# 4-bit rounding in a transformer kernel: scalar forms on VectorE become two-operand ones, and ScalarE takes an absolute value in place of a bit mask

## Chip, core and metric

The kernel runs on one core of a Trainium2 chip. The metric is the device time of one execution in microseconds (us); lower is better. TensorE does the matrix products, VectorE, ScalarE and GpSimd the elementwise work. The profile calls them PE (with PEld for weight loads), DVE, ACT and POOL.

## What is computed

The input is 32 x 256 tokens of 128 features. Two layers follow each other, each with attention and a feed-forward part added to the input. The change touches only the feed-forward part of layer 0, in which every operand of a matrix product is first rounded to 4-bit values in blocks of 16:

```python
_GRID = [0.0, 0.5, 1.0, 1.5, 2.0, 3.0, 4.0, 6.0]
_MID = [0.25, 0.75, 1.25, 1.75, 2.5, 3.5, 5.0]
def fp4_quant_dequant(x):                    # blocks of 16 along the last dim
    scale = max(max|xb| / 6.0, 1e-12)
    xn = xb / scale
    return _GRID[searchsorted(_MID, |xn|)] * sign(xn) * scale
gate = fp4_linear(x, w_gate)                 # both operands rounded, 128 -> 352
y = fp4_linear(x, w_up)
h = silu(gate) * y
return fp4_linear(h, w_down)                 # 352 -> 128
```

Here x is the layer norm of the tokens. Layer 1 (16-head attention and a mixture of 8 experts) is not touched.

## The kernel before

The program is a row of blocks; each ends before the next begins. The block of the change (the feed-forward block from here on) begins about 210 us into the execution and ends about 538 us into it. It handles the tokens in 32 batches of 256 (b), two tiles of 128 tokens side by side in the free dimension. Two batches form a pair (i, 16 in all). All engines run the same loop over pairs in their own instruction streams and meet at semaphores.

Per batch: TensorE multiplies the rounded tokens by the gate and up weights (`gate_up`, line 836), ScalarE applies silu to the gate half (`silu`, line 783), VectorE multiplies by the up half straight from PSUM (`hidden`, line 655, 128x704 elements), and the product `f_hq` is rounded. TensorE transposes it (line 847), ScalarE copies the transpose out (`copy_hqT`, lines 790 and 791), TensorE multiplies by the down weights (line 859), and VectorE adds the result to x and takes layer-norm statistics (`add_ffn`, lines 687 and 691). Per pair: ScalarE normalises the four token tiles that come two pairs later (`norm`, line 760, `f_xn`, 128x512), these are rounded as well, ScalarE normalises the attention result (line 769) and GpSimd scales, shifts and adds it (`residual`, lines 729, 731 and 734).

The rounding is split over two engines. VectorE does `fp4_part`: the block maximum (line 596), the scale (597, one column per block: 128x32 for tokens, 128x44 for hidden values), its reciprocal (598), the scaled values (599), their exponent by a bit mask (601), the exponent raised to at least 1 and multiplied by 1.5 * 2^22 (602), and the addition of that number (603), which drops the low bits. GpSimd does `fp4_finish`: it subtracts the number again (608) and multiplies by the scale (610). Within a step each instruction of VectorE waits for the one before. In the first batch of a pair the tokens (`f_x...`) and the hidden values (`f_q...`) go through the steps side by side; in the second there are hidden values alone. So VectorE's order is: hidden, add_ffn, rounding of both (the even half), then hidden, add_ffn, rounding of hidden values (the odd half).

Of the kernel before, what the change touches and what calls it, by code (L numbers as in the profile page):

```python
# [6 lines left out]
I32 = mybir.dt.int32  # L7
U32 = mybir.dt.uint32
ALU = mybir.AluOpType
# [3 lines left out]
P = 128  # L13
# [27 lines left out]
def build(nc, h, w_lr_t, att, wf_t, ln_gamma, ln_beta, w_gate_up, w_down, w_qkv_t, qk_bias, v_bias,  # L41
# [14 lines left out]
    with ctx:  # L56
# [533 lines left out]
        def fp4_part(dve, src, cols, amax, scale, inv, t1, t2):  # L590
# [15 lines left out]
        def fp4_finish(pool, n, dst, cols, t1, t2, scale, sub, quant):  # L606
# [22 lines left out]
        with nc.Block() as block:  # L629
            @block.vector  # L630
            def _(dve):
# [3 lines left out]
                def quantize_x(p):  # L635
                    return fp4_part(dve, xn[:, :], 2 * S, xa[:, :], xs[:, :], xi[:, :], x1[:, :], x2[:, :])

                def quantize_h(j):
                    return fp4_part(dve, hq[j][:, :], HB, qa[j][:, :], qs[j][:, :], qi[j][:, :], q1[j][:, :], q2[j][:, :])

                def tokens_alone(p):
                    dve.wait_ge(fx_norm, p + 1)
                    if p:
                        dve.wait_ge(fx_quant, p)
                    steps = quantize_x(p)
                    for f in steps[:-1]:
                        ffn.mark(f())
                        own()
                    steps[-1]().then_inc(fx_added, 1)
# [8 lines left out]
                def quantize(b, j, p=None):  # L658
# [7 lines left out]
                    xsteps = quantize_x(p) if p is not None else []  # L666
                    hsteps = quantize_h(j)
                    for i, f in enumerate(hsteps):
# [3 lines left out]
                        if xsteps:  # L672
                            g = xsteps[i]()
                            if last:
                                g.then_inc(fx_added, 1)
# [3 lines left out]
                        if last:  # L679
                            g.then_inc(fh_added, 1)  # L680
                        else:
                            ffn.mark(g)

# [1092 lines left out]
```

## Time and profile before

| | |
|---|---|
| time, median of 3 runs | 1953.91 us (1953.1 to 1955.56) |
| the profiled execution's own time | 1954.75 us |
| its span in the profile | 1952.9 us |
| mean granted TensorE clock | 0.888 of full speed |
| busy over the span | PE 1472.4, DVE 1340.8, POOL 981.6, ACT 879.3 us |
| busy from 300 to 400 us | PE 63.63, DVE 92.93, POOL 65.56, ACT 34.17 us |

Busy times of engines overlap and don't add up to the span. The last row lies wholly in the feed-forward block. An instruction's duration in the timeline runs from the moment it could be issued to its end, so time spent waiting inside the engine is part of it; two instructions of one engine without a dependency overlap a little.

### The profile page before, as it was taken

How to read it: one execution, taken by the hardware profiler on the slowest of the kernel's cores; microseconds unless marked ns; L12 is line 12 of the kernel's file. 1: busy time of each engine (PE TensorE's matmuls, PEld its weight loads, DVE VectorE, ACT ScalarE, POOL GpSimd, SP SyncE). 2: the span in 40 equal slices, each digit the busy share in tenths (PEclk: the TensorE clock that was granted, in tenths of full speed). 3: DMA queues.
4: the chain of work that ended last, by engine and by line, in shares of the span. 5: the costliest groups of instructions: out<-in, count | busy, mean ns of one | idle time of the engine just before them, and what ended most of it. 6: DMA issues, size and time to landing. Idle time of an engine off the chain costs nothing.

```text
span 1952.9 us, 39264 instructions
## 1 busy us (share of the span) xinstructions
PE 1472.4 (75%) x9869; PEld 1049.2 (54%) x9870; DVE 1340.8 (69%) x4228; ACT 879.3 (45%) x1801; POOL 981.6 (50%) x1373
## 2 busy tenths in 40 slices
PE   2547466656672377599999999999999999997664
PEld 1436344444472245366666666666666666665443
DVE  7889799999847355366666666666666666665665
ACT  1431342424231378544444454444444444445664
POOL 1433366666600777644444444444444444446776
PEclk9778787878755699899999999999999999998877
DMA  3000000000030344322332223322223322234454
GB/s 107 0 0 0 1 0 0 0 0 0 1 139 0 79 89 94 76 42 50 53 53 45 44 40 55 53 47 46 40 52 52 51 46 42 48 52 68 102 111 97
DMA packets 105270, 91.44 MB, mean 47 GB/s; under 512 B 13392, under 2 KB 92048, under 8 KB 104832
## 3 DMA queue, kind: packets, MB, share of 16 engines
q1 hardware_dynamic: 92192, 64.15, 19.0%
q0 software_dynamic: 13024, 26.70, 5.2%
q8 instruction: 19, 0.31, 0.1%
q14 instruction: 35, 0.29, 0.1%
HBM read 55.60 MB, written 35.19 MB: 46 GB/s over the span
## 4 chain that ended last, share of the span: by engine, by line
PE 38%; POOL 9%; DVE 8%; issue 8%; DMA 3%; DVEq 1%; ACT 0%; POOLq 0%; ACTq 0%
PE bank L1329 13%; POOL moe_x_rows L1692 6%; PE bank L1352 5%; PE bank L1360 5%; PE bank L1339 5%; PE bank L1391 4%; PE bank L1334 3%; DVE sc L1619 3%; DMA wum<-moe_y_rows,back 2%; DVE hh L1547 2%; POOL wgm L1716 1%; DVE qk L1514 1%; POOL wum L1716 1%; PE bank L1319 1%; PE bank L1379 1%
## 5 line engine op out<-in xcount | busy, mean ns | idle before, releaser
L1619 DVE CUSTOM_DVE_ANT_0 sc<-bank,decay 128x256 f32<-128x256 f32 x1024 | 392.3, 421 | 381.9 <-PE bank L1391 365.6
L1672 POOL TENSOR_SCALAR sc<-sc,rmx 128x256 f32<-128x256 f32 x736 | 358.8, 498 | 452.0 <-DVE rmx L1619 449.1
L1460 ACT ACTIVATE pt<-bank 128x512 f32<-128x512 f32 x512 | 304.3, 594 | 246.0 <-PE bank L1352 231.6
L1352 PE MATMUL bank<-ident,sc 128*128 128x128 f32 x2048 | 321.7, 280 | 12.7 <-ACT sc L1467 12.5
L1352 PEld LDWEIGHTS bank<-ident,sc 128*128 128x128 f32 x2048 | 247.4, 144 | 32.4 <-ACT sc L1467 24.4
L1391 PE MATMUL bank<-kst,qst 96*128 96x256 bf16 x1024 | 203.2, 280 | 39.0 <-DMA kst<-qk_parts 34.7
L836 PE MATMUL bank<-wgu,f_xqT 128*128 128x352 f32 x256 | 116.3, 614 | 86.0 <-DVE f_hq L655 85.5
L1391 PEld LDWEIGHTS bank<-kst,qst 96*128 96x128 bf16 x1024 | 98.3, 100 | 148.3 <-issue 107.9
L1451 ACT ACTIVATE hh<-bank 128x512 f32<-128x512 f32 x138 | 82.7, 599 | 208.4 <-PE bank L1329 208.4
L1360 PE MATMUL bank<-pt,va 128*32 128x256 f32 x2048 | 143.6, 400 | 39.7 <-DVE qk L1514 26.4
L1329 PE MATMUL bank<-wgm,yx 128*128 x276 | 151.7, 631 | 15.3 <-DVE yx L1555 6.2
L1467 ACT ACTIVATE sc<-sc,rmx 128x256 f32<-128x256 f32 x288 | 130.1, 500 | 72.6 <-DVE rmx L1619 71.2
L1339 PE MATMUL bank<-wdm,hT 128*128 x1104 | 149.8, 279 | 0.0
L1692 POOL DMA_INDIRECT moe_x_rows<-y,slot x128 | 125.9, 983 | 41.7 <-issue 41.7
L1329 PE MATMUL bank<-wum,yx 128*128 x276 | 141.4, 594 | 0.0
L1339 PEld LDWEIGHTS bank<-wdm,hT 128*128 128x128 f32 x1104 | 133.9, 191 | 11.8 <-issue 9.5
L836 PEld LDWEIGHTS bank<-wgu,f_xqT 128*128 128x128 f32 x256 | 62.2, 255 | 123.7 <-issue 109.9
L1249 POOL DMA_DIRECT2D xr<-moe_x_rows x143 | 82.7, 578 | 62.3 <-issue 60.4
L783 ACT ACTIVATE f_sg<-bank 128x704 f32<-128x704 f32 x32 | 24.3, 758 | 194.4 <-PE bank L836 194.4
L1360 PEld LDWEIGHTS bank<-pt,va 128*32 128x32 f32 x2048 | 55.3, 112 | 88.3 <-ACT pt L1460 29.2
L1549 DVE SCALAR_TENSOR_TENSOR hh<-hh,bank 128x512 f32<-128x512 f32 x138 | 94.8, 687 | 4.8
L1547 DVE SCALAR_TENSOR_TENSOR hh<-hh,bank 128x512 f32<-128x512 f32 x138 | 94.2, 683 | 0.0
(257 smaller groups left out, 2759.5 us busy)
## 6 DMA issues: line engine op xcount, KB each, us to landing
qk_parts<-qkp SPq DMA_DIRECT2D x33, 384.0 KB
qst<-qk_parts SPq DMA_DIRECT2D x198, 64.0 KB
kst<-qk_parts SPq DMA_DIRECT2D x198, 64.0 KB
xr<-moe_x_rows POOLq DMA_DIRECT2D x143, 64.0 KB, 2.1
moe_y_rows<-yx SPq DMA_DIRECT2D x138, 64.0 KB, 4.1
out_dram<-x SPq DMA_DIRECT2D x4, 896.0 KB
wgm<-in_w_gate_t_dram SPq DMA_DIRECT2D x1, 2048.0 KB, 9.3
wum<-in_w_up_t_dram SPq DMA_DIRECT2D x1, 2048.0 KB, 14.9
```

The lines of the kernel that those rows point to most:

```text
L836: mm = pe.matmul(bank[2 * g + k][:, 0:FI], xqT[j][:, k * P:(k + 1) * P], wgu[:, g * FI:(g + 1) * FI], start=True, stop=True)
L1329: mm = pe.matmul(b[:, :], yx[(i - 2) % TPB][:, D:2 * D], w[:, bass.ds(col, HID)], start=True, stop=True)
L1339: mm = pe.matmul(G_BANK[:, 0:D], hT[:, c * P:(c + 1) * P], wdm[:, bass.ds(col + c * D, D)], start=(c == 0), stop=(c == HC - 1))
L1352: mm = pe.transpose(T_BANK[u % 2][:, c * S + i * P:c * S + (i + 1) * P], sc[u % 4][:, i * S + c * P:i * S + (c + 1) * P], ident[:, :])
L1360: mm = pe.matmul(misc[i * VW:(i + 1) * VW, 0:S], va[j][:, (c * H1 + g * HG + i) * VW:(c * H1 + g * HG + i + 1) * VW], pt[(g % 2) * HG + i] ...
L1391: mm = pe.matmul(S_BANK[s % 2][:, i * S:(i + 1) * S], qst[j][:, s * S + i * P:s * S + (i + 1) * P], kst[j][:, s * S:(s + 1) * S], start=Tr ...
L1460: act.activation(pt[u % (2 * HG)][:, :], T_BANK[u % 2][:, :], ACT.Exp, scale=-1.0).then_inc(exped, 1)
L1467: ins = act.activation(sc[s % 4][:, i * S:(i + 1) * S], sc[s % 4][:, i * S:(i + 1) * S], ACT.Identity, scale=-1.0, bias=rmx[:, q:q + 1])
L1547: dve.scalar_tensor_tensor(hh[:, :], hh[:, :], 1.0, g_bank(i, j)[:, :], ALU.add, ALU.mult).then_inc(h_half, 1)
L1619: ins = dve.tensor_tensor_reduce(sc[s % 4][:, i * S:(i + 1) * S], S_BANK[s % 2][:, i * S:(i + 1) * S], decay[:, i * S:(i + 1) * S], 1.0, - ...
L1672: ins = pool.tensor_scalar(sc[s % 4][:, i * S:(i + 1) * S], sc[s % 4][:, i * S:(i + 1) * S], -1.0, rmx[:, q:q + 1], ALU.mult, ALU.add)
L1692: pool.indirect_dma_start(x_rows[:, :], bass.IndirectOffsetOnAxis(ap=s[:, t:t + 1], axis=0), y[:, t * D:(t + 1) * D], None).then_inc(scatt ...
```

## The change

The rounding is cut in three. VectorE first does `fp4_scaling`: maximum, times 1/6 (as a two-operand instruction with a constant tile read broadcast), maximum with the floor (another one), reciprocal, scaled values. ScalarE then takes `Abs` of the scaled values times 2^22 - 4, in the place of the mask, and VectorE does `round_up`: one raise to at least 1.5 * 2^22, and the addition. GpSimd computes the scale itself, in a small instruction between its two large ones. `add_ffn` now stands between scaling and raise. ScalarE's `size_x` stands behind the normalisation of the attention result and `size_h` at the head of each batch's step, ahead of silu for the next batch.

```diff
+        sixth, floor = sb0("f_sixth", [P, 1]), sb0("f_floor", [P, 1])
+        SHRUNK = (1.0 + 2.0 ** -22) / 6.0
+        GROWN, HALVES = 2.0 ** 22 - 4.0, 1.5 * 2.0 ** 22
...
                 lambda: dve.tensor_reduce(amax, s3, X, ALU.max, apply_absolute_value=True),
-                lambda: dve.tensor_scalar(scale, amax, 1.0 / 6.0, 1e-12, ALU.mult, ALU.max),
-                lambda: dve.reciprocal(inv, scale),
-                lambda: dve.scalar_tensor_tensor(a3, s3, 1.0 - 2.0 ** -22, inv.unsqueeze(2).broadcast_to((P, nblk, BLK)),
-                                                 ALU.mult, ALU.mult),
-                lambda: dve.tensor_scalar(t2.bitcast(I32), t1.bitcast(I32), 0x7F800000, None, ALU.bitwise_and),
-                lambda: dve.tensor_scalar(t2, t2, 1.0, 1.5 * 2.0 ** 22, ALU.max, ALU.mult),
-                lambda: dve.tensor_tensor(t1, t1, t2, ALU.add),
+                lambda: dve.tensor_tensor(inv, amax, sixth[:, 0:1].broadcast_to((P, nblk)), ALU.mult),
+                lambda: dve.tensor_tensor(inv, inv, floor[:, 0:1].broadcast_to((P, nblk)), ALU.max),
+                lambda: dve.reciprocal(inv, inv),
+                lambda: dve.tensor_tensor(a3, s3, inv.unsqueeze(2).broadcast_to((P, nblk, BLK)), ALU.mult),
...
             pool.tensor_tensor(t1, t1, t2, ALU.subtract).then_inc(sub, 1)
-            pool.wait_ge(sub, n + 1)
+            pool.tensor_scalar(scale, amax, 1.0 / 6.0, 1e-12, ALU.mult, ALU.max).then_inc(sub, 1)
+            pool.wait_ge(sub, n * 2 + 2)
...
+                def round_up(b, j, p=None):
+
+                    if p is not None:
+                        dve.wait_ge(x_sized, p + 1)
+                        ffn.mark(dve.tensor_scalar(x2[:, :], x2[:, :], HALVES, None, ALU.max))
+                    dve.wait_ge(h_sized, b + 1)
+                    ffn.mark(dve.tensor_scalar(q2[j][:, :], q2[j][:, :], HALVES, None, ALU.max))
+                    own()
+                    if p is not None:
+                        dve.tensor_tensor(x1[:, :], x1[:, :], x2[:, :], ALU.add).then_inc(fx_added, 1)
+                    dve.tensor_tensor(q1[j][:, :], q1[j][:, :], q2[j][:, :], ALU.add).then_inc(fh_added, 1)
...
                     hidden(i * 2, 0)
+                    scale(i * 2, 0, p)
                     if at_least(i, 1):
                         add_ffn(i * 2 - 2, i - 1)
-                    quantize(i * 2, 0, i + 2 if at_most(i, NP - 3) else None)
+                    round_up(i * 2, 0, p)
                     hidden(i * 2 + 1, 1)
+                    scale(i * 2 + 1, 1)
                     if at_least(i, 1):
                         add_ffn(i * 2 - 1, i - 1)
-                    quantize(i * 2 + 1, 1)
+                    round_up(i * 2 + 1, 1)
...
+                def size_h(b, j):
+                    act.wait_ge(h_scaled, b + 1)
+                    if at_least(b, 2):
+                        act.wait_ge(fh_quant, b - 1)
+                    act.activation(q2[j][:, :], q1[j][:, :], ACT.Abs, scale=GROWN).then_inc(h_sized, 1)
```

VectorE's stream, in the feed-forward block right behind its loop, in a half pair without tokens. The number behind a tile's name is its buffer. First before:

```order
L655 TENSOR_TENSOR f_hq0<-f_sg0,bank 128x704
L687 TENSOR_TENSOR x<-x,bank 128x256
L691 BN_STATS stats<-x 128x6 x2
L596 TENSOR_REDUCE f_qa0<-f_hq0 128x44
L597 TENSOR_SCALAR f_qs0<-f_qa0 128x44
L598 RECIPROCAL f_qi0<-f_qs0 128x44
L599 SCALAR_TENSOR_TENSOR f_q10<-f_hq0,f_qi0 128x704
L601 TENSOR_SCALAR f_q20<-f_q10 128x704
L602 TENSOR_SCALAR f_q20<-f_q20 128x704
L603 TENSOR_TENSOR f_q10<-f_q10,f_q20 128x704
```

Now the same place in the changed kernel:

```order
L656 TENSOR_TENSOR f_hq0<-f_sg0,bank 128x704
L602 TENSOR_REDUCE f_qa0<-f_hq0 128x44
L603 TENSOR_TENSOR f_qi0<-f_qa0,f_sixth 128x44
L604 TENSOR_TENSOR f_qi0<-f_qi0,f_floor 128x44
L605 RECIPROCAL f_qi0<-f_qi0 128x44
L606 TENSOR_TENSOR f_q10<-f_hq0,f_qi0 128x704
L700 TENSOR_TENSOR x<-x,bank 128x256
L704 BN_STATS stats<-x 128x6 x2
L691 TENSOR_SCALAR f_q20<-f_q20 128x704
L695 TENSOR_TENSOR f_q10<-f_q10,f_q20 128x704
```

The addition and the statistics moved from ahead of the block maximum to behind the scaled values; one small instruction came in, one 128x704 instruction went out.

ScalarE's stream for the same pair, before (the attention result, then silu, the two copies of the transpose and the copy of the turned tokens):

```order
L769 ACTIVATE f_ly<-y,f_mr2,rstd2 128x128 x4
L783 ACTIVATE f_sg1<-bank 128x704
L790 ACTIVATE f_hqT1<-bank 128x2x256
L791 ACTIVATE f_hqT1<-bank 96x2x128
L777 ACTIVATE f_xqT1<-bank 128x256
L783 ACTIVATE f_sg0<-bank 128x704
```

And now:

```order
L787 ACTIVATE f_ly<-y,f_mr2,rstd2 128x128 x4
L801 ACTIVATE f_q20<-f_q10 128x704
L813 ACTIVATE f_sg1<-bank 128x704
L820 ACTIVATE f_hqT1<-bank 128x2x256
L821 ACTIVATE f_hqT1<-bank 96x2x128
L807 ACTIVATE f_xqT1<-bank 128x256
L801 ACTIVATE f_q20<-f_q10 128x704
L813 ACTIVATE f_sg0<-bank 128x704
```

Each step begins with the absolute value of the scaled hidden values, which everything behind it on ScalarE now stands behind. The number of table loads in ScalarE's stream is the same in both programs.

## Rows read from the trace of the kernel before

**Rows 1.** Busy us (and count) of PE, PEld, DVE, ACT, POOL in a stretch; PE clock; DMA.

```profile
300.00:400.00 100.00, 63.63 (x283) 44.15 (x283) 92.93 (x148) 34.17 (x80) 65.56 (x47) 0.81 0.00 0
```

**Rows 2.** One tile's instructions, 240 to 530 us: ns min/median/max, first and last start.

```profile
L599 DVE SCALAR_TENSOR_TENSOR f_q<-f_hq,f_qi x30: 893/1676/1956, 239.8 to 522.7; 128x704 f32<-128x704 f32 x30
L603 DVE TENSOR_TENSOR f_q<-f_q x30: 883/892/893, 243.8 to 526.3; 128x704 f32<-128x704 f32 x30
...
L608 POOL TENSOR_TENSOR f_x<-f_x x13: 1755/1757/1765, 256.3 to 493.0; 128x512 f32<-128x512 f32 x13
```

**Rows 3.** Timeline of an odd half: start us, duration us, engine, instruction.

```profile
355.11 1.76 POOL L608 TENSOR_TENSOR f_x<-f_x 128x512 f32<-128x512 f32 x1 [3.44 <-DVE f_x L603]
355.66 0.88 DVE L655 TENSOR_TENSOR f_hq<-f_sg,bank 128x704 f32<-128x704 f32 x1
...
356.95 1.06 POOL L610 TENSOR_TENSOR f_xq<-f_x,f_xs 128x512 f32<-128x512 f32 x1
...
357.57 0.87 DVE L596 TENSOR_REDUCE f_qa<-f_hq 128x44 f32<-128x704 f32 x1
357.97 1.67 POOL L608 TENSOR_TENSOR f_q<-f_q 128x704 f32<-128x704 f32 x1
...
358.47 1.20 DVE L597 TENSOR_SCALAR f_qs<-f_qa 128x44 f32<-128x44 f32 x1
...
359.71 1.39 POOL L610 TENSOR_TENSOR f_hq<-f_q,f_qs 128x704 f32<-128x704 f32 x1
...
360.17 1.67 DVE L599 SCALAR_TENSOR_TENSOR f_q<-f_hq,f_qi 128x704 f32<-128x704 f32 x1
...
363.81 0.88 DVE L655 TENSOR_TENSOR f_hq<-f_sg,bank 128x704 f32<-128x704 f32 x1
```

**Rows 4.** Timeline of the even half just before it.

```profile
343.79 0.88 DVE L655 TENSOR_TENSOR f_hq<-f_sg,bank 128x704 f32<-128x704 f32 x1
...
344.11 1.65 ACT L760 ACTIVATE f_xn<-x,f_mr,rstd 128x128 f32 x4
...
347.37 1.28 POOL L729 TENSOR_TENSOR f_ly<-f_ly,gamma 128x512 f32<-128x512 f32 x1 [0.27 <-ACT f_ly L769]
...
348.73 1.26 POOL L731 TENSOR_TENSOR f_ly<-f_ly,beta 128x512 f32<-128x512 f32 x1
...
349.49 1.05 DVE L599 SCALAR_TENSOR_TENSOR f_x<-f_xn,f_xi 128x512 f32<-128x512 f32 x1
...
350.19 1.49 POOL L734 TENSOR_TENSOR x<-x,f_ly 128x512 f32 x1 [0.19 <-POOL f_ly L731]
350.47 1.96 DVE L599 SCALAR_TENSOR_TENSOR f_q<-f_hq,f_qi 128x704 f32<-128x704 f32 x1
```

**Rows 5.** Single lines of the kernel, whole span: ns min/median/max, first and last start.

```profile
L597 DVE TENSOR_SCALAR f_qs<-f_qa x32: 171/670/1282, 228.7 to 529.7; 128x44 f32<-128x44 f32 x32
L608 POOL TENSOR_TENSOR f_x<-f_x x16: 1266/1757/1852, 215.9 to 493.0; 128x512 f32<-128x512 f32 x16
L1672 POOL TENSOR_SCALAR sc<-sc,rmx x736: 471/482/750, 828.2 to 1774.3; 128x256 f32<-128x256 f32 x184
```

**Rows 6.** Timeline at 960 us, in layer 1.

```profile
960.26 0.69 DVE L1565 TENSOR_TENSOR qk<-qk,qkp 128x512 f32<-128x512 f32 x1
...
960.55 1.21 POOL L1672 TENSOR_SCALAR sc<-sc,rmx 128x256 f32<-128x256 f32 x2 [0.90 <-DVE rmx L1619]
```

**Rows 7.** As rows 5, each line alone: small forms, and ScalarE reading SBUF.

```profile
L123 DVE TENSOR_TENSOR ln_a<-stats x3: 269/270/270, 31.8 to 543.6; 128x64 f32<-128x64 f32 x3
...
L951 POOL IOTA part_i<- x1: 129/129/129, 546.4 to 546.4; 128x1 int32 x1
...
L472 ACT ACTIVATE e_all<-srm x1: 630/630/630, 139.7 to 139.7; 128x512 f32<-128x512 f32 x1
```

**Rows 8.** Groups by line and shape, 300 to 400 us: count, busy us, mean ns, idle before.

```profile
L601 DVE TENSOR_SCALAR f_q<-f_q 128x704 int32<-128x704 int32 x10 | 5.2, 523 | 0.2
L598 DVE RECIPROCAL f_qi<-f_qs 128x44 f32<-128x44 f32 x11 | 4.4, 402 | 0.2
```

More of the change, by code:

```diff
@@ L588, in build, with fp4_scaling @@
         ffn = Count(sem("f_dve"))
-        def fp4_part(dve, src, cols, amax, scale, inv, t1, t2):
+        sixth, floor = sb0("f_sixth", [P, 1]), sb0("f_floor", [P, 1])
+        x_scaled, x_sized = sem("f_x_scaled"), sem("f_x_sized")
+        h_scaled, h_sized = sem("f_h_scaled"), sem("f_h_sized")
+        SHRUNK = (1.0 + 2.0 ** -22) / 6.0
+        GROWN, HALVES = 2.0 ** 22 - 4.0, 1.5 * 2.0 ** 22
+        def fp4_scaling(dve, src, cols, amax, inv, t1):
             nblk = cols // BLK
@@ L644, in tokens_alone @@
                         dve.wait_ge(fx_quant, p)
[L645 to L649, printed above, removed]
+                    for i, f in enumerate(fp4_scaling(dve, xn[:, :], 2 * S, xa[:, :], xi[:, :], x1[:, :])):
+                        if i:
+                            own()
+                        (f().then_inc(x_scaled, 1) if i == 4 else ffn.mark(f()))
+                    dve.wait_ge(x_sized, p + 1)
+                    ffn.mark(dve.tensor_scalar(x2[:, :], x2[:, :], HALVES, None, ALU.max))
+                    own()
+                    dve.tensor_tensor(x1[:, :], x1[:, :], x2[:, :], ALU.add).then_inc(fx_added, 1)
                 def hidden(b, j):
@@ L656, in hidden, with scale @@
                                       up, ALU.mult).then_inc(hidden_ready, 1)
-                def quantize(b, j, p=None):
+                def scale(b, j, p=None):
                     if p is not None:
@@ L665, in quantize @@
                     dve.wait_ge(hidden_ready, b + 1)
-                    xsteps = quantize_x(p) if p is not None else []
-                    hsteps = quantize_h(j)
+                    xsteps = fp4_scaling(dve, xn[:, :], 2 * S, xa[:, :], xi[:, :], x1[:, :]) if p is not None else []
+                    hsteps = fp4_scaling(dve, hq[j][:, :], HB, qa[j][:, :], qi[j][:, :], q1[j][:, :])
                     for i, f in enumerate(hsteps):
@@ L694, in body @@
                     if not isinstance(i, int):
[L695 removed]
+                        ffn.enter(i - 1, 5 * 3 + 4, NP - 3)
+                    p = i + 2 if at_most(i, NP - 3) else None
                     hidden(i * 2, 0)
+                    scale(i * 2, 0, p)
                     if at_least(i, 1):
                         add_ffn(i * 2 - 2, i - 1)
[L699 removed]
+                    round_up(i * 2, 0, p)
                     hidden(i * 2 + 1, 1)
+                    scale(i * 2 + 1, 1)
                     if at_least(i, 1):
                         add_ffn(i * 2 - 1, i - 1)
[L703 removed]
+                    round_up(i * 2 + 1, 1)
                     if not isinstance(i, int):
                         ffn.leave()
+                ffn.mark(dve.memset(sixth[:, :], SHRUNK))
+                ffn.mark(dve.memset(floor[:, :], 1e-12))
                 ffn.mark(dve.scalar_tensor_tensor(mr[:, :], mean[:, :], -1.0, rstd[:, :], ALU.mult, ALU.mult))
@@ L771, in attention, with size_x @@
                     ins.then_inc(ly_ready, 1)
+                def size_x(p):
+                    act.wait_ge(x_scaled, p + 1)
+                    if at_least(p, 1):
+                        act.wait_ge(fx_quant, p)
+                    act.activation(x2[:, :], x1[:, :], ACT.Abs, scale=GROWN).then_inc(x_sized, 1)
+                def size_h(b, j):
[3 more added lines that the diff above has]
+                    act.activation(q2[j][:, :], q1[j][:, :], ACT.Abs, scale=GROWN).then_inc(h_sized, 1)
                 def copy_xqT(b, j):
@@ L810, in _ @@
                 norm(0)
+                size_x(0)
                 norm(1)
+                size_x(1)
                 copy_xqT(0, 0)
```

22 lines of the change are left out of this document (12 added, 10 removed).

## The prediction

> **What bounds the kernel now.** I read the busy shares by stretch first, then the groups and single tiles of the feed-forward block, and then its timeline, instruction by instruction, for one pair of batches. The busy shares show that from 300 to 400 us VectorE is busy for 92.93 us of 100, with GpSimd at 65.56 and ScalarE at 34.17 [rows 1]. So VectorE sets the pace, and only this block is touched. A pair takes 19.73 us: GpSimd's subtraction for the tokens starts at 256.3 the first and at 493.0 the 13th time, and 236.7 / 12 = 19.73 [rows 2].
>
> But much of VectorE's busy time is waiting inside an instruction. The small scale instruction takes 0.17 us at best and 1.28 at worst [rows 5]. The one in the timeline starts at 358.47 and ends at 359.67; GpSimd's subtraction ends at 359.64 [rows 3]. So it stood until GpSimd was done and then needed 0.03 us. The scaled values take 0.89 at best and 1.96 at worst [rows 2]; the one at 360.17 ends 0.74 after GpSimd's multiplication ends at 361.10 [rows 3], and the two at 349.49 and 350.47 end 0.55 and 0.75 us after the two GpSimd instructions that were under way [rows 4]. I take from this: an instruction held up this way ends its own duration less 0.14 us after the other engine's. It goes the other way too: the token subtraction needs 1.27 us at best and 1.76 in the loop [rows 5], where it starts on VectorE's addition for the tokens while the one for the hidden values is still running [rows 3].
>
> **Do two-operand instructions stand in this queue?** The change replaces the small scalar form by two plain two-operand forms. Whether those also wait for GpSimd decides the sum. The addition that held up GpSimd's subtraction is itself such a form, with both operands in SBUF. In layer 1 another one, 0.69 us long from 960.26, overlaps two GpSimd instructions that take 1.21 together [rows 6], against 2 x 0.48 as usual [rows 5]. So they take what GpSimd needs. That they wait for GpSimd in their turn no row shows, since none of them ever began behind it (the addition's durations are 883 to 893 ns) [rows 2]; but the scaled-value form, which also reads two tensors, does. I take it that they wait. On the page "SBUF — State Buffer", section "Who interferes with whom", the Trainium skill says the same and speaks against this change: a VectorE instruction with two SBUF inputs contends with a GpSimd instruction that reads SBUF, whoever comes first having the shared port for its whole length. By that rule the sum is the one below; if only scalar forms took the port, it would be that of the second rival.
>
> **The edits.** Out of VectorE's stream go, per rounding, a mask (0.52 us for hidden values, about 0.4 for tokens) [rows 8], and the scale instruction (0.17 when it isn't held). In come two small two-operand ones. Their bounds are 0.17, the scalar form's best [rows 5], and 0.27 for 64 columns [rows 7]; I take 0.20, as 44 is fewer than 64. The raise stays at 0.52. ScalarE gets an absolute value: 0.63 us for 512 columns from SBUF [rows 7], between 0.63 and 0.63 x 704/512 = 0.87 for 704; I take 0.80. GpSimd gets a small scalar form between its two: at least 0.13, the shortest instruction it has [rows 7], and at most 0.48 for 256 columns [rows 5]. I take 0.20, since 44 columns are nearer to the first. And add_ffn, which takes 1.03 us from hidden's end at 356.54 to the maximum at 357.57 [rows 3], moves from ahead of the maximum to behind the scaled values, where it covers the absolute value.
>
> **The odd half, laid out.** Time runs from hidden's start. Before, GpSimd's token multiplication ends at 2.35, its hidden subtraction at 3.98, its hidden multiplication at 5.44; the scaled values end at 6.18; mask, raise and addition bring the next hidden to 8.15 [rows 3]. After: hidden ends at 0.88, the maximum at 1.78. GpSimd runs 0.14 later per small instruction, since that starts just before the subtraction ends and the multiplication then waits for it: token multiplication to 2.49, hidden subtraction 2.45 to 4.12, multiplication 4.34 to 5.73. The first small instruction is ready at 1.81, is held to 2.49 and ends at 2.55. The second is ready at 2.58, finds the subtraction under way and ends at 4.18. Reciprocal (0.43 [rows 8]) to 4.64. Scaled values: held to 5.73, ended at 6.47. So the 1.03 us gained ahead is all spent waiting; this point hangs on GpSimd in both kernels and comes 0.29 later. Behind it stand add_ffn (to 7.51), the raise (to 8.03; the absolute value is done by about 7.5) and the addition (to 8.95), and the next hidden starts at 8.87. That is 0.72 more: + 0.29 + 1.03 - 0.55 for the mask, with rounding.
>
> **The even half.** Before, 11.87 us in this pair [rows 3, 4], and 19.73 - 8.15 = 11.58 as the mean. After: the token maximum can't start before ScalarE's norm, which ends 1.97 after hidden starts [rows 4]; before, add_ffn ran in that time, now VectorE idles about 1.2 us. Both maxima are done by about 3.6. GpSimd's three residual instructions follow each other from 3.58 [rows 4]. The first small one for the tokens gets in ahead, the one for the hidden values is held to 4.85, the token floor to 6.2, the other ends at 6.4. Both reciprocals take about 0.75, to 7.1. GpSimd's last one runs to about 7.66, so the token values end at 8.21 (+ 0.55) and the hidden ones at 9.0, against 8.64 before [rows 4]. Then add_ffn to 10.05, two raises to 10.9, two additions, and the next hidden at 12.4. That is 0.8 above the mean.
>
> **Sum.** 8.87 + 12.4 = 21.27 a pair against 19.73, + 1.54. It holds for the 13 pairs with tokens: + 20.0. At the start two token roundings run alone: each gets one small instruction more, and an absolute value with two hand-overs (about 0.85) for a mask (0.4), + 0.65 each, + 1.3. The last pairs have no tokens and wait less; I take off 1. Together + 20.3 on the profiled execution's 1954.75 us, whose time is 0.84 above the median of the runs, so the median becomes 1974. Bounds: 0.1 us more for GpSimd's small instruction, three a pair, costs up to 0.3 a pair or 4 us, so its 0.48 gives + 11 and its 0.13 gives - 3; the small two-operand ones at 0.17 or 0.27 give - 1 or + 2.5. Since the first bound lies mostly above, I say 1975. The other engines keep a little slack: silu for the next even half is done at about 8.25, 0.6 before hidden needs it.
>
> **The rivals.** (1) The small two-operand ones aren't held, the large ones are. Odd half: reciprocal done at 2.7, scaled values held to 4.12 and ended at 4.86, add_ffn to 5.9, but now GpSimd's multiplication, itself held up, runs to about 6.3 and the raise stands until 6.7; next hidden at about 7.6. Even half: 11.9 to 12.7, depending on which of the three residual instructions the two large ones meet. That is 19.5 to 20.4 a pair, 3 us less to 9 more in all: 1951 to 1963. For it speaks that a small instruction may fit into the gap of 0.07 to 0.2 us between two GpSimd instructions; against it that the small scalar form is seen held for over a microsecond. (2) On the other side: two-operand instructions take no part in the queue at all, only the raise does. Then the odd half is VectorE's own work: 1.78 + 0.4 + 0.43 + 0.89, add_ffn 1.03, raise 0.52, addition 0.89 = about 6.1; the even half about 10.3, as the norm still ends at 1.97. 16.4 against 19.73 over 13 pairs is - 43: 1911. It decides if the small ones show 0.2 us while GpSimd is busy; the held-up GpSimd instructions [rows 5, 6] speak against it. (3) The absolute value is late: it is behind up to three other instructions of ScalarE. In the odd half it has 1.03 us of add_ffn to hide in and needs 0.8 with hand-over; were it 0.87 and each hand-over 0.2, VectorE would wait about 0.25 a half, + 6 in all: 1981.
>
> **Chances.** The forecast with (3) 0.72; (1) 0.14, of which 0.05 is no change, 0.04 faster and 0.05 slower; (2) 0.14. A measurement of this kernel tells about 0.2% (4 us) from no change. Faster 0.18, same 0.05, slower 0.77. The range leaves out (2) and little else: from 1950, the low end of (1), to 1988, the forecast with GpSimd's small instruction at its bound and a little of (3).
>
> **What would show it.** In the changed profile: the multiplication by the constant tile and the floor instruction at 0.2 us and 1.3 to 1.6 us in turn, above all the floor of the odd half at about 1.6; the scaled values still at 1.1 to 1.9; VectorE idle for about 1 us before the token maximum, released by ScalarE's norm; GpSimd's small instruction near 0.2; token subtractions 21.2 us apart. If the small ones all take 0.2 us, (1) or (2) holds. I would be wrong if GpSimd's three residual instructions came at another time against the even half's chain, so that fewer of the steps meet one, or if the queue lets VectorE in ahead of GpSimd where both are ready within a few hundredths of a microsecond.

## The result and the profile after

The changed kernel takes 1981.61 us (median of 4 runs, 1980.92 to 1983.84); the kernel before took 1954.47 us in runs beside it (1953.1 to 1955.56). The ratio is 1.0141, with a 95% interval of 1.0124 to 1.0159: 1.4% slower, 27.1 us. The forecast was 1975 with a range of 1950 to 1988. In the profiled execution (1980.92 us, span 1979.0, mean granted clock 0.887 of full speed as against 0.888) all the loss lies in the feed-forward block. From its first VectorE instruction to layer 1's first on GpSimd it took 336.3 us before (210.0 to 546.3) and takes 364.6 now (208.3 to 572.9). What stands ahead of it is 1.7 us shorter, and what follows takes 1406.1 us, against 1406.6 before. (The block's last statistics, in the kernel before, end at 543.6; the 538 us given above for its end was too early.)

One stretch of the block (columns as in [rows 1]):

```profile
300.00:400.00 100.00, 61.75 (x260) 46.55 (x261) 91.50 (x134) 39.78 (x89) 62.47 (x55) 0.80 0.00 0
```

VectorE's busy share hardly moved from [rows 1], 91.50 us of 100 after 92.93, though each pair now takes longer. ScalarE has more to do, GpSimd issues more instructions and is busy a smaller share. So VectorE's share stayed, while the work it does in the stretch fell (134 instructions for 148): what grew is waiting inside instructions.

Now single tiles, one after the other, from 240 to 550 us: the tokens' (`f_x`), the hidden values' (`f_q`), and the two small tiles with the reciprocals (columns as in [rows 2]):

```profile
L606 DVE TENSOR_TENSOR f_x<-f_xn,f_xi x13: 1011/1020/1137, 253.0 to 513.1; 128x512 f32<-128x512 f32 x13
L611 POOL TENSOR_TENSOR f_x<-f_x x13: 1759/1762/1766, 258.6 to 518.8; 128x512 f32<-128x512 f32 x13
```

```profile
L606 DVE TENSOR_TENSOR f_q<-f_hq,f_qi x30: 877/1951/2103, 242.7 to 547.2; 128x704 f32<-128x704 f32 x30
L801 ACT ACTIVATE f_q<-f_q x30: 789/790/792, 244.8 to 548.9; 128x704 f32<-128x704 f32 x30
```

```profile
L603 DVE TENSOR_TENSOR f_qi<-f_qa,f_sixth x30: 190/912/1315, 239.6 to 546.2; 128x44 f32<-128x44 f32 x30
L604 DVE TENSOR_TENSOR f_qi<-f_qi,f_floor x30: 189/235/1598, 240.6 to 546.5; 128x44 f32<-128x44 f32 x30
```

```profile
L603 DVE TENSOR_TENSOR f_xi<-f_xa,f_sixth x13: 286/429/442, 250.6 to 510.6; 128x32 f32<-128x32 f32 x13
L604 DVE TENSOR_TENSOR f_xi<-f_xi,f_floor x13: 1136/1144/1305, 251.0 to 511.1; 128x32 f32<-128x32 f32 x13
```

The token subtractions stand 260.2 / 12 = 21.68 us apart, against 19.73 in [rows 2]. The small two-operand instructions that the change brought in take 0.19 us at best and up to 1.60. GpSimd's new instruction (by its line, over the block):

```profile
L612 POOL TENSOR_SCALAR f_qs<-f_qa x32: 357/358/401, 242.2 to 561.8; 128x44 f32<-128x44 f32 x32
L612 POOL TENSOR_SCALAR f_xs<-f_xa x16: 317/318/348, 216.0 to 520.6; 128x32 f32<-128x32 f32 x16
```

It takes 0.32 us for the tokens and 0.36 for the hidden values, where the forecast took 0.20 for either. The odd half of one pair, to be laid beside [rows 3]:

```profile
346.12 1.76 POOL L611 TENSOR_TENSOR f_x<-f_x 128x512 f32<-128x512 f32 x1 [4.12 <-DVE f_x L694]
346.66 0.88 DVE L656 TENSOR_TENSOR f_hq<-f_sg,bank 128x704 f32<-128x704 f32 x1
...
347.96 0.32 POOL L612 TENSOR_SCALAR f_xs<-f_xa 128x32 f32<-128x32 f32 x1
348.36 1.06 POOL L614 TENSOR_TENSOR f_xq<-f_x,f_xs 128x512 f32<-128x512 f32 x1
...
348.57 0.91 DVE L603 TENSOR_TENSOR f_qi<-f_qa,f_sixth 128x44 f32<-128x44 f32 x1
349.38 1.67 POOL L611 TENSOR_TENSOR f_q<-f_q 128x704 f32<-128x704 f32 x1
349.51 1.59 DVE L604 TENSOR_TENSOR f_qi<-f_qi,f_floor 128x44 f32<-128x44 f32 x1
351.13 0.36 POOL L612 TENSOR_SCALAR f_qs<-f_qa 128x44 f32<-128x44 f32 x1
...
351.57 1.38 POOL L614 TENSOR_TENSOR f_hq<-f_q,f_qs 128x704 f32<-128x704 f32 x1
351.60 2.10 DVE L606 TENSOR_TENSOR f_q<-f_hq,f_qi 128x704 f32<-128x704 f32 x1
...
353.74 0.79 ACT L801 ACTIVATE f_q<-f_q 128x704 f32<-128x704 f32 x1 [7.82 <-DVE f_q L606]
...
354.73 0.51 DVE L691 TENSOR_SCALAR f_q<-f_q 128x704 f32<-128x704 f32 x1
```

Read VectorE's three held instructions against GpSimd's. The first small one ends at 349.48, when GpSimd's token multiplication (to 349.42) is over. The second ends at 351.10, 0.05 after the subtraction (351.05). The scaled values end at 353.70, 0.75 after the multiplication (352.95). Between GpSimd's subtraction and its multiplication there are now 0.48 us for the tokens (347.88 to 348.36) and 0.52 for the hidden values (351.05 to 351.57), where there were 0.08 and 0.07 [rows 3].

And the even half that follows it, to be laid beside [rows 4]:

```profile
356.08 0.88 DVE L656 TENSOR_TENSOR f_hq<-f_sg,bank 128x704 f32<-128x704 f32 x1
...
357.94 0.69 DVE L602 TENSOR_REDUCE f_xa<-f_xn 128x32 f32<-128x512 f32 x1 [0.98 <-ACT f_xn L778]
...
359.80 1.33 POOL L747 TENSOR_TENSOR f_ly<-f_ly,gamma 128x512 f32<-128x512 f32 x1
...
360.03 1.14 DVE L604 TENSOR_TENSOR f_xi<-f_xi,f_floor 128x32 f32<-128x32 f32 x1
...
361.20 1.26 POOL L749 TENSOR_TENSOR f_ly<-f_ly,beta 128x512 f32<-128x512 f32 x1
...
362.66 1.48 POOL L752 TENSOR_TENSOR x<-x,f_ly 128x512 f32 x1 [0.19 <-POOL f_ly L749]
362.94 1.95 DVE L606 TENSOR_TENSOR f_q<-f_hq,f_qi 128x704 f32<-128x704 f32 x1
...
368.20 0.88 DVE L656 TENSOR_TENSOR f_hq<-f_sg,bank 128x704 f32<-128x704 f32 x1
```

VectorE stands idle 0.98 us ahead of the token maximum until ScalarE's norm is done, and the token floor and the scaled values are each held behind one of the three residual instructions. The half lasts 12.12 us; the odd one lasted 356.08 - 346.66 = 9.42.

Not every even half runs like this one. Of the 13 that follow the first, 8 take 12.12 us and 5 take 12.45. In the longer ones the hidden values' first small instruction is held too (here in the half that starts at 334.21):

```profile
337.94 1.31 DVE L603 TENSOR_TENSOR f_qi<-f_qa,f_sixth 128x44 f32<-128x44 f32 x1
...
339.29 1.30 DVE L604 TENSOR_TENSOR f_xi<-f_xi,f_floor 128x32 f32<-128x32 f32 x1
```

GpSimd's first residual instruction starts at 337.93 there and VectorE is held behind it. In the half shown above the two start at 359.80 and 359.81, and VectorE's takes 0.19.

### The profile page after: what moved, and what is told of

The parts are those of the page before. It is cut to its first block, busy times and chain, and to the rows that moved or that the text cites. A ratio compares the mean times of both kernels' runs of the same rounds, so it can differ in the third digit from the quotient of the medians.

```text
span 1979.0 us, 39446 instructions
## 1 busy us (share of the span) xinstructions
PE 1479.9 (75%) x9869; PEld 1064.1 (54%) x9870; DVE 1358.2 (69%) x4230; ACT 907.3 (46%) x1849; POOL 991.8 (50%) x1421
## 4 chain that ended last, share of the span: by engine, by line
PE 38%; POOL 10%; DVE 8%; issue 8%; DMA 2%; DVEq 0%; ACT 0%; POOLq 0%; ACTq 0%
PE bank L1364 13%; POOL moe_x_rows L1727 6%; PE bank L1387 5%; PE bank L1395 5%; PE bank L1374 5%; PE bank L1426 3%; PE bank L1369 3%; DVE sc L1654 3%; DVE hh L1582 2%; DMA wum<-moe_y_rows,back 2%; POOL wgm L1751 2%; POOL wum L1751 2%; DVE qk L1549 1%; PE bank L1414 1%; PE bank L1354 1%
## 5 line engine op out<-in xcount | busy, mean ns | idle before, releaser
L894 PE MATMUL bank<-wdn,f_hqT 128*128 128x128 f32 (+1 forms) x384 | 77.9, 378 | 105.2 <-ACT f_hqT L821 105.2
L894 PEld LDWEIGHTS bank<-wdn,f_hqT 128*128 128x128 f32 (+1 forms) x384 | 69.4, 276 | 113.2 <-ACT f_hqT L821 113.2
L871 PE MATMUL bank<-wgu,f_xqT 128*128 128x352 f32 x256 | 104.7, 564 | 10.6 <-DVE f_hq L656 10.6
L1395 PEld LDWEIGHTS bank<-pt,va 128*32 128x32 f32 x2048 | 54.7, 110 | 86.2 <-ACT pt L1495 29.2
```

Of the source, the lines that this page charges most:

```text
L894: mm = pe.matmul(D_BANK[:, k * D:(k + 1) * D], hqT[j][0:m, o:o + P], wdn[0:m, c * D:(c + 1) * D], start=(c == 0), stop=(c == DC - 1))
L1395: mm = pe.matmul(misc[i * VW:(i + 1) * VW, 0:S], va[j][:, (c * H1 + g * HG + i) * VW:(c * H1 + g * HG + i + 1) * VW], pt[(g % 2) * HG + i] ...
```

## The experiments

Each block length below runs from VectorE's first instruction of the feed-forward block to layer 1's first on GpSimd, in the profiled execution, as above. A difference in us is that of the median from the kernel before in the same job (1954.5 to 1955.6).

### Each half of the change alone

`small_only` is the kernel before with the small two-operand forms and GpSimd's scale, but mask, two-operation raise and add_ffn as they were:

```diff
-                lambda: dve.tensor_scalar(scale, amax, 1.0 / 6.0, 1e-12, ALU.mult, ALU.max),
-                lambda: dve.reciprocal(inv, scale),
-                lambda: dve.scalar_tensor_tensor(a3, s3, 1.0 - 2.0 ** -22, inv...)
+                lambda: dve.tensor_tensor(inv, amax, sixth..., ALU.mult),
+                lambda: dve.tensor_tensor(inv, inv, floor..., ALU.max),
+                lambda: dve.reciprocal(inv, inv),
+                lambda: dve.tensor_tensor(a3, s3, inv..., ALU.mult),
...
             pool.tensor_tensor(t1, t1, t2, ALU.subtract).then_inc(sub, 1)
+            pool.tensor_scalar(scale, amax, 1.0 / 6.0, 1e-12, ALU.mult, ALU.max).then_inc(sub, 1)
```

> The kernel before with one part of the change alone: two small two-operand instructions in place of the scalar form, GpSimd computes the scale between its two large instructions; mask, raise and add_ffn stay as they were. Theory A (the small forms wait for GpSimd and GpSimd's extra instruction delays what VectorE waits for): nearly the whole loss stands here, a pair 1.2 to 1.4 us longer, 16 to 22 us more than before, about 1973. Rival B (the loss comes from the detour over ScalarE and from add_ffn's new place): within 5 us of before.

1983.72 us, ratio 1.0156 [1.0139, 1.0173], + 29.2. `abs_only` is the other half: the scale stays one scalar instruction on VectorE; the mask goes, ScalarE takes the absolute value, one raise, add_ffn moved.

```diff
-                lambda: dve.tensor_scalar(t2.bitcast(I32), t1.bitcast(I32), 0x7F800000, None, ALU.bitwise_and),
-                lambda: dve.tensor_scalar(t2, t2, 1.0, 1.5 * 2.0 ** 22, ALU.max, ALU.mult),
...
+                    act.activation(q2[j][:, :], q1[j][:, :], ACT.Abs, scale=GROWN).then_inc(h_sized, 1)
...
+                    ffn.mark(dve.tensor_scalar(q2[j][:, :], q2[j][:, :], HALVES, None, ALU.max))
```

> The kernel before with the other part alone: absolute value on ScalarE, one raise on VectorE, add_ffn between scaling and raise; the scale stays a scalar form on VectorE and GpSimd's stream is that of before. Theory A: the mask saved (0.52 and 0.43 us) is about what add_ffn costs behind the held scaled values; within 5 us of before. Rival B: most of the loss of 26 us is here, 15 us or more above before.

1951.23 us, 0.9985 [0.9975, 0.9995], - 3.3. The halves add up, + 29.2 - 3.3 = + 25.9 against + 27.1 measured together. So the whole loss comes with the small instructions and GpSimd's share, and the exchange of a mask for an absolute value gives back a little. In `small_only` one sees a held two-operand instruction without ScalarE's absolute value and with add_ffn in its old place (timeline, odd half, then its tile from 245 to 500 us):

```profile
347.08 1.67 POOL L611 TENSOR_TENSOR f_q<-f_q 128x704 f32<-128x704 f32 x1
...
347.18 1.63 DVE L600 TENSOR_TENSOR f_qi<-f_qa,f_sixth 128x44 f32<-128x44 f32 x1
```

```profile
L600 DVE TENSOR_TENSOR f_qi<-f_qa,f_sixth x24: 190/1450/1632, 250.3 to 496.8; 128x44 f32<-128x44 f32 x24
```

It starts 0.10 after GpSimd's subtraction and ends 0.06 after it. The scalar form of before was held at this place as well (1.20 in [rows 3]), so the hold by itself is not what this half lost. The odd half is 9.00 us for 8.15, which is what GpSimd's two small instructions delay, and the even half 12.37 for 11.55: there the small scalar forms were not held, and the two-operand ones are, up to 1.31. The loss was larger than the 16 to 22 expected. Its pairs are 21.38 us apart, 1.65 over before. In the profiled execution, 28.5 us longer, 12 such periods make + 19.9, the two ends of the block + 3.0 and + 4.0 (the first holds one more pair), the untouched layer 1 + 2.6, and what stands ahead of the block - 1.0. Why layer 1 took longer stays open. So does the last end, which grew by 0.8 in the changed kernel: the three halves behind the last tokens, from hidden to hidden, take 25.4 us before, 27.4 here and 23.4 in the changed kernel.

### GpSimd's small instruction

The changed kernel, with the scale computed by ScalarE (its copy with a factor of 1/6, without the floor of 1e-12) in place of GpSimd:

```diff
-            pool.tensor_scalar(scale, amax, 1.0 / 6.0, 1e-12, ALU.mult, ALU.max).then_inc(sub, 1)
...
+                    act.activation(qs[j][:, :], qa[j][:, :], ACT.Copy, scale=1.0 / 6.0).then_inc(h_scale, 1)
```

> The changed kernel, the scale computed by ScalarE (a copy times 1/6, which leaves out the floor of 1e-12) in place of GpSimd's small instruction. Theory A: GpSimd's token and hidden subtractions are followed at once by the multiplications; the point on which VectorE hangs comes 0.36 + 0.32 us earlier in the odd half and 0.36 earlier in the even one: 0.6 to 0.7 us a pair, 8 to 10 us less than the changed kernel, about 1972. Rival: GpSimd's instruction is hidden in its idle time (it is idle 35% of the block), no change against the changed kernel.

1970.44 us, 1.0084 [1.0068, 1.0101], + 16.0: 11 us less than the changed kernel. The gap on GpSimd is closed again (timeline, odd half):

```profile
344.61 1.67 POOL L612 TENSOR_TENSOR f_q<-f_q 128x704 f32<-128x704 f32 x1
344.74 1.59 DVE L605 TENSOR_TENSOR f_qi<-f_qi,f_floor 128x44 f32<-128x44 f32 x1
346.35 1.38 POOL L614 TENSOR_TENSOR f_hq<-f_q,f_qs 128x704 f32<-128x704 f32 x1
```

The multiplication starts 0.07 after the subtraction's end. The odd half lasts 8.56 us (hidden at 342.30 and 350.86) for 9.42, and the even half 12.11 (to 362.97) for 12.12. So the small instruction costs 0.86 an odd half, which is 0.40 + 0.45 as the two gaps said, and nothing against the even halves of 12.12 (the expectation had put 0.36 there); 14 x 0.86 = 12.

The small two-operand ones are still held (here 1.59). What that costs is seen against `abs_only`, which has one scalar instruction on VectorE for the scale, and the scaled values in a scalar form, and is otherwise the same but for ScalarE's copy. `scale_on_act` is 19.2 us slower. Its odd half is 8.56 us for 7.20, its even half 12.11 for 12.37; over the 14 pairs that makes 17.0 us, and the three halves behind them 2.0. The odd half of `abs_only` (timeline):

```profile
357.62 0.49 DVE L603 TENSOR_SCALAR f_qs<-f_qa 128x44 f32<-128x44 f32 x1
...
358.61 1.84 DVE L605 SCALAR_TENSOR_TENSOR f_q<-f_hq,f_qi 128x704 f32<-128x704 f32 x1
```

The one scalar form is held for GpSimd's token multiplication only (to 358.07), and the scaled values stand behind the subtraction (to 359.70). With two small forms, the second stands behind the subtraction, and the scaled values behind the multiplication that follows. So the second small instruction costs VectorE one more of GpSimd's turns. Of the 30.4 us between `abs_only` and the changed kernel, 19.2 are this and 11.2 GpSimd's small instruction.

### The cover of the absolute value

The changed kernel with add_ffn back ahead of the scaling:

```diff
                     hidden(i * 2 + 1, 1)
-                    scale(i * 2 + 1, 1)
                     if at_least(i, 1):
                         add_ffn(i * 2 - 1, i - 1)
+                    scale(i * 2 + 1, 1)
                     round_up(i * 2 + 1, 1)
```

> The changed kernel with add_ffn back ahead of the block maximum. If add_ffn's new place costs 1.03 us a half behind the point that hangs on GpSimd, this takes it off; but then nothing covers the absolute value (0.79 and two hand-overs, about 1.05 us a half). Both together: within 4 us of the changed kernel (1978 to 1986). Rival: the place of add_ffn alone made the loss, and this is back near before (under 1965).

1988.12 us, 1.0179 [1.0157, 1.0201], + 33.6, and 6.5 more than the changed kernel, just above the 1978 to 1986 expected; its four runs spread from 1984.28 to 1992.3. One odd half in the timeline of the profiled one (1984.93):

```profile
352.28 0.21 DVE L603 TENSOR_TENSOR f_qi<-f_qa,f_sixth 128x44 f32<-128x44 f32 x1
352.52 0.20 DVE L604 TENSOR_TENSOR f_qi<-f_qi,f_floor 128x44 f32<-128x44 f32 x1
...
353.22 1.56 DVE L606 TENSOR_TENSOR f_q<-f_hq,f_qi 128x704 f32<-128x704 f32 x1
...
355.64 0.53 DVE L691 TENSOR_SCALAR f_q<-f_q 128x704 f32<-128x704 f32 x1 [0.86 <-ACT f_q L801]
```

The absolute value now lies open, 0.86 us of idle time. But this half lasts 9.27 us (hidden at 347.74 and 357.01), no longer than the 9.42 of the changed kernel, since add_ffn stands in time that was spent waiting anyway. Of the even halves 11 take about 12.05 and 3 take 13.03, so that the mean pair is 21.5 us, no longer than the changed kernel's 21.6. The three halves behind the last tokens are what grew: 28.5 us for 23.4. There the uncovered absolute value costs time. In the odd half shown, the small forms come late: they run beside GpSimd's small instruction (352.21 to 352.57), ahead of the multiplication, and take 0.2 us each. And yet the scaled values end, as ever, 0.74 behind GpSimd's multiplication (352.65 + 1.39 = 354.04, and 354.78). So once the scaled values begin behind the subtraction, it is GpSimd's own chain that sets this point, whether the small ones are held or not.

### Do the two-operand forms wait because both operands are in SBUF?

If so, moving one operand to PSUM must let them pass, with the same instructions in the same order. That needs a free PSUM bank. `x_moved` only frees it: the turned tokens go into unused columns of the bank pair for the turned hidden values, with two more waits.

```diff
-        D_BANK, X_BANK = bank[6], bank[7]
+        D_BANK = bank[6]
+        X_BANK = H_BANKS[:, :, DC * P:(DC + 1) * P]
```

> A control for the next three: the changed kernel, with the turned tokens in the free columns of the two banks that hold the turned hidden values, which leaves one PSUM bank to VectorE alone. The copy of the turned hidden values now waits for TensorE's two token transposes behind it (about 0.4 us). None of it is on VectorE's path: within 4 us of the changed kernel.

1983.11 us, 1.0144 [1.0126, 1.0162], + 27.6: like the changed kernel, and so a fair base. `const_psum` puts the two constant tiles into the free bank:

```diff
-        sixth, floor = sb0("f_sixth", [P, 1]), sb0("f_floor", [P, 1])
+        sixth, floor = bank[7][:, 0:1], bank[7][:, 1:2]
```

> The control with the two constant tiles in that PSUM bank, so that the small two-operand instructions read one operand from SBUF and one from PSUM; nothing else differs. Theory A (two operands in SBUF make them wait for GpSimd): all small ones take about 0.2 us, the odd half no longer stands behind GpSimd's subtraction, and a pair is about 2 us shorter: 25 to 30 us less than the control, near the kernel before. Rival C (any instruction of VectorE waits while GpSimd runs, or the small ones wait for something else): no change against the control.

1966.76 us, 1.0062 [1.0045, 1.0079], 16.3 less than `x_moved`. The small tile from 245 to 500 us, first in `x_moved`, then in `const_psum`:

```profile
L604 DVE TENSOR_TENSOR f_qi<-f_qa,f_sixth x23: 190/917/1318, 252.9 to 492.3; 128x44 f32<-128x44 f32 x23
L605 DVE TENSOR_TENSOR f_qi<-f_qi,f_floor x23: 190/192/1598, 255.5 to 494.9; 128x44 f32<-128x44 f32 x23
```

```profile
L604 DVE TENSOR_TENSOR f_qi<-f_qa,bank x25: 191/194/201, 250.1 to 499.6; 128x44 f32<-128x44 f32 x25
L605 DVE TENSOR_TENSOR f_qi<-f_qi,bank x25: 193/194/201, 250.4 to 499.9; 128x44 f32<-128x44 f32 x25
...
L607 DVE TENSOR_TENSOR f_q<-f_hq,f_qi x24: 1946/2125/2307, 253.0 to 489.8; 128x704 f32<-128x704 f32 x24
```

With one operand in PSUM the small ones never take more than 0.201 us; with both in SBUF up to 1.598. They do run beside a busy GpSimd (timeline, odd half):

```profile
363.90 1.06 POOL L615 TENSOR_TENSOR f_xq<-f_x,f_xs 128x512 f32<-128x512 f32 x1
...
364.34 0.20 DVE L605 TENSOR_TENSOR f_qi<-f_qi,bank 128x44 f32<-128x44 f32 x1
```

That settles for these instructions that they wait when both operands are in SBUF, and not when one is in PSUM. The trace of before had a hint of it: `hidden`, which reads its second operand from PSUM, takes 0.88 us from 355.66 while GpSimd's subtraction runs [rows 3]. But the gain fell short of the 25 to 30 expected: the scaled values now arrive early and are held every time, 1.95 to 2.31 us. And the even half meets a second wait (timeline):

```profile
352.45 0.69 DVE L603 TENSOR_REDUCE f_xa<-f_xn 128x32 f32<-128x512 f32 x1 [2.15 <-ACT f_xn L779]
```

The odd half fell to 8.05 us from 9.4, the even half grew to 12.77, with 2.15 us idle before the token maximum. `inv_psum` puts the reciprocals and the constant 1/6 into PSUM, so that the scaled values have an operand there too (the floor has its other operand there and goes back to SBUF):

```diff
+        xi = bank[7][:, S:S + 32]
+        qi = [bank[7][:, S + 32 + 44 * j:S + 76 + 44 * j] for j in range(2)]
...
-        sixth, floor = bank[7][:, 0:1], bank[7][:, 1:2]
+        sixth, floor = bank[7][:, 0:1], sb0("f_floor", [P, 1])
```

> The control with one constant tile and the reciprocals in the PSUM bank, so that the scaled values too read one operand from SBUF alone; only the raise and the addition still can wait for GpSimd. Theory A: scaled values at 0.7 and 0.9 us instead of 1.0 and 2.0, a pair about 3.7 us shorter than in the control, 50 to 58 us less than the control and about 30 less than before, near 1925. Rival C: no change.

1934.25 us, 0.9896 [0.9879, 0.9912], - 21.3 and 48.9 less than `x_moved`, a little short of the 50 to 58 expected. Its tile `f_q` from 245 to 500 us:

```profile
L609 DVE TENSOR_TENSOR f_q<-f_hq,bank x28: 880/886/886, 250.8 to 495.0; 128x704 f32<-128x704 f32 x28
...
L694 DVE TENSOR_SCALAR f_q<-f_q x28: 508/518/1552, 253.1 to 496.8; 128x704 f32<-128x704 f32 x28
L698 DVE TENSOR_TENSOR f_q<-f_q x28: 883/1368/1957, 254.3 to 497.4; 128x704 f32<-128x704 f32 x28
```

The scaled values take 0.88 us in all 28, where they took up to 2.1 and 2.3. The wait moved on to what stands further behind: above all the addition, a plain two-operand form of full size, now 1.96 in the odd halves where it never exceeded 0.893 in [rows 2]. The raise (a scalar form with one SBUF operand) is held there once, 1.55 for its 0.52.

### The norm that the token maximum waits for

`after_norm` is the changed kernel with ScalarE's norm issued half a pair earlier:

```diff
                 def body(i):
-                    if at_most(i, NP - 3):
-                        norm(i + 2)
...
                     step(i * 2, 0)
+                    if at_most(i, NP - 4):
+                        norm(i + 3)
                     step(i * 2 + 1, 1)
```

> The changed kernel with ScalarE's norm of the next tokens moved from behind the copies of the transpose to ahead of the odd batch's absolute value, so that it is done before VectorE wants the token maximum. The mean idle time of 1 us before that maximum goes. Theory A (what follows stands behind GpSimd's three residual instructions anyway): the time goes into the small instructions' waits instead, within 4 us of the changed kernel. Rival: the idle time counts, 13 us less, about 1969.

1981.44 us, 1.0135 [1.0118, 1.0152]: no change from the changed kernel's 1981.61. The 0.98 us of idle time there cost nothing, since what stands behind it waits for GpSimd anyway. `const_norm` makes the same edit to `const_psum`.

> The same move in the kernel with the constants in PSUM, where VectorE sat idle 2.15 us before the token maximum. Theory A (the small forms are free there, so the even half begins when norm lets it, and this is why that kernel gained only 16 us where 25 to 30 were expected): about 15 us less than that kernel, 1948 to 1956. Rival: the scaled values are held by GpSimd all the same, no change.

1940.18 us, 0.9925 [0.9908, 0.9942], - 14.5 where `const_psum` had + 11.2, so 25.7 less, and more than the 15 expected. The token maximum now starts without idle time (343.41), and the even half of one pair is 10.71 us for 12.77. The scaled values are still held there (1.66 and 1.96 us), but behind the first and the second residual instruction of GpSimd, where in `const_psum` it was the second and the third. In `after_norm` the small forms use up the time won, and it stays the second and the third. The same edit is worth nothing or over 20 us, by whether it brings the scaled values in front of one GpSimd instruction more.

### Versions that beat both

`before_psum` is the kernel before, with the maxima and the reciprocals in the freed bank.

```diff
+        xi = bank[7][:, S:S + 32]
+        qi = [bank[7][:, S + 32 + 44 * j:S + 76 + 44 * j] for j in range(2)]
+        xa = bank[7][:, S + 128:S + 160]
+        qa = [bank[7][:, S + 160 + 44 * j:S + 204 + 44 * j] for j in range(2)]
```

> The kernel before with the block maxima and the reciprocals in a PSUM bank of VectorE's own (turned tokens moved as in the control); the same instructions in the same order. Theory A: the scalar form and the scaled values no longer wait for GpSimd, only mask, raise and addition can: a pair about 1.1 us shorter, 15 to 22 us less than before, about 1935. Rival C: no change against before.

1934.05 us, 0.9898 [0.9883, 0.9913], - 21.0. So the kernel before lost time to the same wait. (The tokens' move to the other bank is in this too; alone it wasn't run on the kernel before.) `abs_psum` adds the half of the change that `abs_only` has:

> Maxima and reciprocals in the PSUM bank, the scale as a scalar form on VectorE as before, GpSimd's stream as before, and the half of the change that moves the mask to ScalarE with add_ffn over it. Theory A: with nothing in the scaling held by GpSimd the mask's saving counts: a pair 2.3 to 2.5 us shorter than before, 35 to 42 us less, about 1915, and about 20 less than with the mask on VectorE.

1914.34 us, 0.9793 [0.978, 0.9807], - 40.7. The absolute value is worth 19.7 here and 3.3 in `abs_only`. The scaled values, from 245 to 500 us, and the token maximum in the timeline:

```profile
L610 DVE SCALAR_TENSOR_TENSOR f_q<-f_hq,bank x30: 880/886/889, 250.4 to 492.0; 128x704 f32<-128x704 f32 x30
```

```profile
351.17 0.69 DVE L607 TENSOR_REDUCE bank<-f_xn 128x32 f32<-128x512 f32 x1 [2.12 <-ACT f_xn L782]
```

The 2.12 us of waiting for the norm are the next thing to take away, which `abs_psum_norm` does with the edit of `after_norm`:

> The same move in the fastest kernel so far (maxima and reciprocals in PSUM, absolute value on ScalarE, scale on VectorE), where VectorE is idle 2.12 us a pair before the token maximum. Theory A: about 1.3 us a pair of it come off, 12 to 20 us less, near 1898. Rival: norm ahead of the absolute value delays the latter and the raise, no gain.

1901.08 us, 0.9725 [0.9709, 0.9742], - 53.6: 2.75% faster than the kernel before and 4.1% faster than the changed one. A pair takes 16.19 us (hidden at 301.90 and 318.09). From 300 to 400 us:

```profile
300.00:400.00 100.00, 73.84 (x355) 54.25 (x354) 93.42 (x162) 57.04 (x122) 78.82 (x55) 0.86 0.00 0
```

VectorE shows the same busy share as in [rows 1], now for 162 instructions instead of 148 and with over a fifth more pairs in the time.

## Why the prediction was right in direction and 7 us short

- **VectorE sets the pace, by waiting for GpSimd.** Right. With one operand of its small forms and of its scaled values in PSUM, and the order of its work unchanged, the kernel became 48.9 us faster (`inv_psum` against `x_moved`).
- **Two-operand forms wait too.** Right, and shown, where before it was only taken so: the small ones up to 1.60 us, the addition up to 1.96 in `inv_psum`, and 0.20 and 0.89 always for two-operand forms of the same two sizes with an operand in PSUM. The Trainium skill's "SBUF — State Buffer", section "Who interferes with whom", says that two SBUF inputs on VectorE contend with a GpSimd instruction that reads SBUF; the traces agree. The rival on the other side, that they take no part (1911), fell with this, and so did the one in which the small ones are never held (1951 to 1963). What that rival laid out for a pair is seen in `const_psum`, where they do pass: 8.05 and 12.77 us, for 7.6 and 11.9 to 12.7.
- **The held instructions, one by one.** The floor of the odd half at about 1.6: 1.59. The scaled values' end, 0.74 after GpSimd's multiplication in the working: 0.75. Also the 1.03 us gained ahead of the maximum were spent waiting. The scaled values of the odd half, forecast at 1.9 at most, take up to 2.10.
- **GpSimd's small instruction: the mis-sized term.** The working took 0.20 us, let it start just ahead of the subtraction's end, and counted 0.14 for each delay. It measured 0.32 and 0.36, starts 0.08 after that end, and the multiplication starts 0.08 after it in turn: 0.40 and 0.45 of delay. The odd half was forecast at 8.87 and came out at 9.42, 0.55 more, of which the two delays are 0.40 + 0.45 - 0.28 = 0.57. `scale_on_act` took them away and gave 8.56, beside the 8.87 - 0.28 = 8.59 that the rest of the working makes. I had gone from the IOTA's 0.13 [rows 7] and the 0.48 for 256 columns [rows 5] towards the former, because 44 columns seemed near to it. With 0.32 for 32 columns, 0.36 for 44 and 0.48 for 256, the 256-column row was the nearer one: columns count for little at these sizes.
- **The bound on it.** At 4 us for each 0.1 on three a pair, 0.32 to 0.36 would have given + 5 to + 6. The extra delay was 0.57 a pair, or 7.4 on the 13 pairs of the sum: more by the hand-over, which no bound had held. It comes from the two of the odd half. The even halves of the loop take 12.11 without the third (`scale_on_act`) and 12.26 in the mean with it.
- **The even half.** Forecast 12.4, measured 21.68 - 9.42 = 12.26 in the mean. The idle time before the token maximum was forecast at about 1.2 and was 0.98, released by the norm. The first small instruction for the tokens was to take 0.2 and took 0.43, held by GpSimd's multiplication. In the 5 longer halves the rest went as laid out. In the one from 334.21, counted from hidden's start, the hidden values' first small one ends at 5.04 (forecast 4.85), the token floor at 6.38 (6.2), the token values at 8.33 (8.21), and the half at 12.45. In the other 8 the laid-out hold of the hidden values' small instruction is missing: it takes 0.19, the token floor is held behind the first residual instruction instead of the second and ends at 5.09, the token values at 6.93. Only the last residual instruction brings the end back near the forecast (hidden values at 8.81 for 9.0, the half at 12.12). The prediction had named such a race of a few hundredths of a microsecond as a way to be wrong; it is worth 0.33 us a half, and that the mean comes near 12.4 is in part luck.
- **The number of pairs.** The sum took 13. There are 16 roundings of tokens, two alone and 14 in pairs; 13 lie wholly in the window of [rows 2]. That miscount is one pair's 1.54, and with the measured 1.95 it gives 14 x 1.95 = 27.3, near the total by chance. The block grew by 28.3: 12 periods (+ 23.5), + 4.0 up to the first subtraction in the loop, and + 0.8 behind the last, where the forecast took 1 off. In the + 4.0 the first pair has only about 1.2 (20.8 us after 19.6), and the way to the first hidden, with the two roundings alone, 3.0 (18.0 after 15.0) where the forecast had 1.3: a second term that was too small.
- **The absolute value is hidden.** Right in the changed kernel: it ends at 354.53, the raise starts at 354.73, behind add_ffn. The rival that it is late (1981) has the right total for the wrong reason; the measured 1981.61 comes from VectorE's waits for GpSimd.

## What to carry to other kernels

Before making a small VectorE instruction cheaper in form, look at its minimum and maximum duration. Where they lie far apart, lay it beside GpSimd's instructions: if it ends each time just after one of them, it is waiting for GpSimd, and two instructions in its place can wait twice. Put one of its operands in PSUM instead, if columns are free, and look then at what stands next, because the wait moves along the chain. And a small instruction on GpSimd is not free: with 32 or 44 columns it put off what stood behind it by 0.40 and 0.45 us, and where VectorE waited for that (the odd half) the time was lost.

## What the runs showed of the hardware

- A scalar form on GpSimd with 32 columns takes 0.32 us and with 44 columns 0.36 in the changed kernel; ScalarE's copy with a factor takes 0.22 for the same 44 columns (`scale_on_act`).
- One operand in PSUM is enough to take a VectorE instruction out of the wait for GpSimd: 0.194 us in the median and 0.201 at most for 128x44, 0.880 to 0.889 for 128x704, with GpSimd busy alongside.
- A VectorE instruction that is held ends its own free duration less about 0.14 us after GpSimd's: 0.05 for the 128x44 floor (351.10 after 351.05) and 0.75 for the scaled values (353.70 after 352.95).
- A scalar form whose one tensor lies in SBUF is held as well: the raise takes 1.04 us for its 0.52 in the odd halves of `const_psum` (368.36 to 369.40, with GpSimd's multiplication ending at 369.02).
- GpSimd's small instruction did not hold VectorE's: beside its 0.36 us the two small forms took 0.21 and 0.20 in `add_ahead`.
